# Openings with all three key chunks of batch 1 ahead of batch 0's scores, and GpSimd as the one that masks tiles 8 and 9

## The chip, the cores and the metric

The kernel runs on one core of a Trainium2 chip. The metric is the device time of one execution in microseconds. Three runs of the kernel before gave 914.12, 917.63 and 918.83 us, median 917.63.

## The reference, cut to what matters

Two layers on `x` (16 batches of 56 tokens, width 128): in each, a gated cross attention to a context of 1500 tokens per batch, then a gated feed forward part. Here only the cross attention matters, with 16 heads of width 8. Layer 0 adds a bias per key; layer 1 adds projection biases and masks keys with an integer mask of 56 x 1500:

```
x = x + tanh(g_xattn[0]) * L0_xattn(layernorm(x), ctx, ctx, key_bias, ...)
x = x + tanh(g_ffn[0])   * L0_ffn(layernorm(x), ...)
x = x + tanh(g_xattn[1]) * L1_xattn(layernorm(x), ctx, ctx, mask, ...)
x = x + tanh(g_ffn[1])   * L1_ffn(layernorm(x), ...)

# L1_xattn
scores = einsum('bhqd,bhkd->bhqk', qh, kh) / sqrt(DK)
scores = where(mask == 0, -1e9, scores)
attn   = softmax(scores, axis=-1)
x      = einsum('bhqk,bhkd->bhqd', attn, vh)
```

## The kernel before

`cross_attention(L)` is called once per layer, `masked` being true for layer 1. A batch's 1500 keys are projected in three chunks of 500 (`keys`, one PSUM bank each) and scored in twelve tiles of 125 keys (`scores`, two PSUM halves in turn). Each key is split into a high part, which ScalarE writes (`high`), and a low part, which VectorE computes from the same PSUM bank and the high part (`low`); SP copies both into `ks` by DMA (`spread_keys`), in twelve transfers per batch. VectorE's `bound` takes the maximum over the finished high part (`kmax`), a small matmul makes a bound of each score from it, `shifts` turns it into rows that SP copies into the queries (`shift_rows`), and `judge` writes a flag that every engine's `exact` reads to choose a path. With these inputs the short path is taken.

ScalarE's `exps` turns one tile's scores into probabilities in one of eight slots of `prob`. `products` multiplies four tiles' probabilities by the values (a quad; three quads per batch) into one PSUM bank; VectorE's `finish` divides and frees that bank, which the next batch's quad 0 waits for (`pv_read`).

The loop runs over the batches, two per turn. Each engine has its instructions in an order written out by hand, twelve steps `kt` per batch, and semaphores join them. At step `kt` TensorE makes the scores of tile kt + 4, at kt 5 to 7 the key chunks of the batch after next, and after kt 3, 7 and 11 the products of quads 0, 1 and 2. From kt 8 on the scores are those of the next batch's tiles 0 to 3.

In layer 1 masked keys are dropped in two ways. For ten of twelve tiles VectorE multiplies the probabilities of two tiles at a time by `keep` (1792 elements per partition, in place), at odd steps, once `exps` of the later tile is done: (4, 5) at kt 1, (6, 7) at kt 3, (8, 9) at kt 5, (0, 1) and (2, 3) of the next batch at kt 9 and 11. At kt 7, where tiles 10 and 11 would come, there is none. For tiles 10 and 11 TensorE adds -1e30 to the dropped scores with two bf16 matmuls per tile ahead of the four score matmuls (`ADDED`, `drop_rows`, `spread_s`). `products` waits for as many masks as its quad needs (`keep_done`). VectorE's other steps in layer 1 are `judge` at kt 2, `low` at kt 3 to 5, `bound` at kt 6, `exact` at kt 7, and `shifts` and `finish` after kt 11. GpSimd only runs `exact`.

The opening, ahead of the loop, handles batch 0's keys, the queries of all batches (`part`, `part_late`: VectorE splits them after ScalarE has rounded them, and they lie in the buffer that later holds `prob`, so `exps` waits for the last of them) and the start of batch 1: key chunks 0 and 1 ahead of batch 0's scores, chunk 2 between scores 2 and 3. Batch 0's last values wait for `low` of chunk 2, as they use its PSUM bank.

Of the kernel before, what the change touches and what calls it, by code (L numbers as in the profile page):

```python
# [16 lines left out]
BF16 = mybir.dt.bfloat16  # L17
I32 = mybir.dt.int32
U32 = mybir.dt.uint32
ALU = mybir.AluOpType  # L20
# [4 lines left out]
B, S, D, H, DH = 16, 56, 128, 16, 8  # L25
SK = 1500
KT, NKT = 125, 12
# [6 lines left out]
GC = HG * QP  # L34
KC = 500
NKC = SK // KC
# [3 lines left out]
QUAD = 4  # L40
NVC = NKT // VC
LAG = 4
NP = 8
ADDED = (10, 11)

# [29 lines left out]
def program(nc, a, out):  # L75
    ctx = ExitStack()
    with ctx:
        def sb(name, shape, dt=F32, scope=ctx):
            return scope.enter_context(nc.sbuf_tensor(name, shape, dt))
# [61 lines left out]
        keep, drop = sb("keep", [KT, NKT, S]), sb("drop", [KT, NKT, S])  # L141
        drop_rows = sb("drop_rows", [S, len(ADDED) * KT], BF16)
        spread_s = sb("spread_s", [S, S], BF16)
        q_scale = sb("q_scale", [128, S])
# [97 lines left out]
        def cross_attention(L):  # L242
            own = ExitStack()
            with own:
                def s(name):
                    return sem(f"L{L}_{name}", own)
# [46 lines left out]
                ks_in = [s(f"ks_in{p}") for p in range(2)]  # L293
                rows_in = [s(f"rows_in{p}") for p in range(2)]
                k_proj, kh_done, kl_done = s("k_proj"), s("kh_done"), s("kl_done")
                v_proj, v_done = s("v_proj"), s("v_done")
# [27 lines left out]
                def after(t, u, k):  # L324

                    return t * 2 + (u + k), (u + k) % 2, t + (u + k) // 2
# [92 lines left out]
                with nc.Block() as block:  # L419
# [59 lines left out]
                    def _(pe):  # L479
                        def keys(n, p, m, c):  # L480

                            if c == 0:
                                pe.wait_ge(ctx_in[p], m * 16 + 16)
                            nc.tensor.matmul(banks[c][:, 0:KC], wkT[:, :], ctx_sb[:, p, KC * c:KC * c + KC],  # L484
                                             start=True, stop=True).then_inc(k_proj, 1)
# [46 lines left out]
                        def scores(n, p, m, kt):  # L532
                            if kt == 0:
                                pe.wait_ge(ks_in[p], m * (16 * 3 * NG) + 16 * 3 * NG)
                                pe.wait_ge(rows_in[p], m * 32 + 32)
                                pe.wait_ge(qs_done, n * HG + HG)
                                pe.wait_ge(ex_done, n + 1)
                            if not (isinstance(n, int) and n == 0 and kt < 2):
                                pe.wait_ge(exp_done, n * NKT + (kt - 1))
                            added = masked and kt in ADDED  # L540
                            if added:
                                at = KT * (kt - ADDED[0])
                                for half in range(2):
                                    nc.tensor.matmul(
                                        scores_ps[0:KT, kt % 2, half, 0:2 * GC].rearrange("k (h c) -> k h c", c=S),
                                        drop_rows[:, at:at + KT],
                                        spread_s[:, :].unsqueeze(1).broadcast_to([S, H // 2, S]),
                                        start=True, stop=False, skip_group_check=True)
                            for g in range(NG):
                                last = nc.tensor.matmul(  # L550
                                    scores_ps[0:KT, kt % 2, g // 2, GC * (g % 2):GC * (g % 2) + GC],
                                    ks[p][:, g, KT * kt:KT * kt + KT], qs[p][:, g, :], start=not added, stop=True,
                                    skip_group_check=added)
                            last.then_inc(s_done, 1)

                        def products(n, p, quad):
# [4 lines left out]
                            if masked:  # L561
                                pairs = (NKT - len(ADDED)) // 2
                                pe.wait_ge(keep_done, n * pairs + min(QUAD * (quad + 1) // 2, pairs))
                            if not masked or QUAD * (quad + 1) > ADDED[0]:
                                pe.wait_ge(exp_done, n * NKT + QUAD * (quad + 1))
# [37 lines left out]
                        pe.wait_ge(ex_read, NKT)  # L603
                        for c in range(2):
                            pe.wait_ge(v_done, c + 1)
                            keys(1, 1, 0, c)
# [7 lines left out]
                        scores(0, 0, 0, 2)  # L614
                        pe.wait_ge(flag_done, 1)
                        keys(1, 1, 0, 2)
                        scores(0, 0, 0, 3)
# [46 lines left out]
                    def _(act):  # L664
# [64 lines left out]
                        absolute(9)  # L729
                        high(1, 1, 0)  # L730
                        high(1, 1, 1)
                        act.wait_ge(parted_late, 4)
# [4 lines left out]
                        exps(0, 0, 2)  # L737
                        high(1, 1, 2)
                        exps(0, 0, 3)
# [29 lines left out]
                    def _(dve):  # L769
# [189 lines left out]
                        exact(0, 0)  # L959
                        for c in range(2):  # L960
                            low(1, 1, c)
                        for f in range(LATE, 9):
                            part_late(f)
                        low(1, 1, 2)
                        dve.wait_ge(abs_done, 2)
# [9 lines left out]
                        def body(t, u, nxt, nxt2):  # L975
# [3 lines left out]
                            for kt in range(NKT):  # L979
                                if masked and kt % 2 and (kt + LAG) % NKT not in ADDED:  # L980
                                    if kt + LAG < NKT:
                                        mask(b, u, kt + LAG - 1)
                                    elif nxt:
                                        mask(n, p, kt + LAG - 1 - NKT)
# [25 lines left out]
                    def _(pool):  # L1010
# [17 lines left out]
                        exact(0)  # L1028

                        def body(t, u, nxt, nxt2):  # L1030
                            if nxt:
                                exact(after(t, u, 1)[0])
                        batches(pool, body)

# [34 lines left out]
        def self_attention(own_masks):  # L1069
# [3 lines left out]
            with own:  # L1073
# [3 lines left out]
                def s(name):  # L1077
                    return sem("sa_" + name, own)
# [27 lines left out]
                with nc.Block() as block:  # L1106
# [6 lines left out]
                    def _(pool):  # L1113
# [27 lines left out]
                        pool.tensor_scalar(mask_f[:, :], mask_f[:, :], 1.0, None, ALU.add).then_inc(mk, 1)  # L1141
                        pool.tensor_copy(spread_s[:, :], ident[0:S, 0:S])
                        folded, n, step = mask_i[:, :].bitcast(F32), SK, 2
                        while n > 1:
# [16 lines left out]
                        pool.tensor_scalar(mask_f[:, :], mask_f[:, :], row_none[:, :], None, ALU.max).then_inc(mk, 1)  # L1161
                        pool.wait_ge(mk, step + 2)
                        pool.tensor_scalar(drop_rows[:, :], mask_f[:, KT * ADDED[0]:KT * ADDED[0] + len(ADDED) * KT],
                                           BIG, -BIG, ALU.mult, ALU.add)

# [691 lines left out]
```

## Time and profile before

| what | value |
|---|---|
| runs shown, median (lowest to highest) | 917.63 us (914.12 to 918.83) |
| the profiled execution | 916.66 us, its span 914.9 us |
| busy, share of the span | TensorE 85%, VectorE 64%, ScalarE 59%, GpSimd 6% |
| layer 0's cross attention | about 15 to 345 us |
| layer 0's feed forward | about 345 to 520 us |
| layer 1's cross attention | about 525 to 863 us |
| layer 1's feed forward | 871 us to the end |
| mean granted clock of TensorE | 0.911; 0.50 from 550 to 560 us, 1.00 from 562 to 857 us |

The profile is one execution. Its timeline gives each instruction's start and length; an idle stretch of the engine ahead of it stands in brackets with what ended it. Times are microseconds from the start of the span. The stages follow one another, each layer's work needs the sum that the one before leaves, so a stage that gets shorter brings the later ones forward. DVE is VectorE, ACT ScalarE, POOL GpSimd, PE TensorE; "L855" is line 855 of the kernel.

### The profile page before, as it was taken

What the parts mean: (1) busy time and instruction counts of PE and PEld (TensorE: products, weight loads), DVE (VectorE), ACT (ScalarE), POOL (GpSimd) and SP (SyncE); (2) the same over time, 40 slices, a digit from 0 to 9 for tenths busy, and PEclk for the clock granted to TensorE, in tenths of its full rate; (3) what the DMA queues carried; (4) which work ended last, traced back from release to release, by engine and by line L of the source; (5) the groups of instructions that cost most, each with busy time, mean ns of one, the idle gap of its engine ahead of it and who ended that gap; (6) DMA issues with size and microseconds to landing.
All of it is one profiled execution on the core that took longest, in us unless ns stands there. A gap on an engine that the chain in (4) does not pass through costs nothing. (4 is left out here: it accounts for less than half of the span.)

```text
span 914.9 us, 26143 instructions
## 1 busy us (share of the span) xinstructions
PE 777.7 (85%) x9955; PEld 589.2 (64%) x9956; DVE 587.4 (64%) x1163; ACT 541.3 (59%) x744; POOL 56.0 (6%) x54
## 2 busy tenths in 40 slices
PE   3788999999999874676999688999999999999724
PEld 1476778777877773345666446777777777767613
DVE  6544555555554425783444676878888888887786
ACT  2765677667766643343222256787877778787422
POOL 5100000000000000920000000000000000000040
PEclk9899999999999996556799887999999999999965
DMA  3496767775777600000111145677765777754000
GB/s 118 102 216 143 172 147 173 188 177 135 180 191 168 132 11 15 1 1 14 33 52 34 74 102 136 150 171 166 180 144 135 164 166 178 164 135 104 1 23 21
DMA packets 34710, 105.66 MB, mean 115 GB/s; under 512 B 11443, under 2 KB 17584, under 8 KB 34664
## 3 DMA queue, kind: packets, MB, share of 16 engines
q1 hardware_dynamic: 29768, 80.46, 40.0%
q10 hardware_dynamic: 4896, 24.58, 8.7%
q8 instruction: 29, 0.48, 0.2%
q14 instruction: 17, 0.14, 0.1%
HBM read 30.59 MB, written 0.46 MB: 34 GB/s over the span
## 5 line engine op out<-in xcount | busy, mean ns | idle before, releaser
L550 PE MATMUL scores_ps<-qs,ks 128*125 128x224 f32 x1536 | 279.0, 308 | 24.6 <-ACT L_prob L682 19.2
L550 PEld LDWEIGHTS scores_ps<-qs,ks 128*125 128x125 f32 x1536 | 202.8, 191 | 89.6 <-issue 47.0
L682 ACT ACTIVATE L_prob<-scores_ps,L_key_bias 125x896 f32<-125x896 f32 x192 | 187.3, 1010 | 82.8 <-PE scores_ps L550 81.3
L682 ACT ACTIVATE L_prob<-scores_ps 125x896 f32<-125x896 f32 x192 | 173.0, 917 | 69.0 <-PE scores_ps L550 66.3
L855 DVE TENSOR_TENSOR L_prob<-L_prob,keep 125x1792 f32<-125x1792 f32 x80 | 159.8, 2017 | 28.2 <-ACT L_prob L682 27.1
L572 PE MATMUL low_ps<-L_prob,v_sb 125*18 125x112 f32 (+1 forms) x6144 | 166.3, 260 | 1.7 <-ACT L_prob L682 0.7
L572 PEld LDWEIGHTS low_ps<-L_prob,v_sb 125*18 125x18 f32 (+1 forms) x6144 | 142.4, 99 | 13.1 <-issue 2.4
L490 PE MATMUL low_ps<-wvT_sb,ctx_sb 128*125 128x128 f32 x768 | 122.0, 284 | 1.3 <-DVE k_low L773 1.3
L484 PE MATMUL low_ps<-ctx_sb,wkT_sb 128*128 128x500 f32 x192 | 108.0, 653 | 14.2 <-DMA ctx_sb<-ctxT 5.2
L490 PEld LDWEIGHTS low_ps<-wvT_sb,ctx_sb 128*125 128x125 f32 x768 | 99.9, 191 | 13.4 <-issue 11.6
L880 DVE COPY v_sb<-low_ps 125x512 f32<-125x512 f32 x45 | 31.2, 692 | 58.9 <-PE low_ps L490 56.1
L773 DVE SCALAR_TENSOR_TENSOR k_low<-low_ps,k_high 128x500 fp32r<-128x500 f32 x48 | 32.6, 679 | 55.5 <-ACT k_high L671 55.5
L1500 PE MATMUL scores_ps<-hT,moe_w 128*128 128x448 f32 x128 | 52.3, 565 | 0.7 <-PEq L1391 0.7
L778 DVE TENSOR_REDUCE L_kmax<-k_high 128x1 f32<-128x1500 f32 x30 | 51.2, 1705 | 0.0
L1529 ACT ACTIVATE moe_act_a<-scores_ps 128x448 f32<-128x448 f32 x32 | 17.4, 544 | 52.0 <-PE scores_ps L1500 52.0
L484 PEld LDWEIGHTS low_ps<-ctx_sb,wkT_sb 128*128 128x128 f32 x192 | 32.2, 206 | 23.9 <-issue 10.2
L773 DVE SCALAR_TENSOR_TENSOR k_low<-low_ps,bk_sb,k_high 128x500 fp32r<-128x500 f32 x48 | 35.2, 732 | 16.9 <-ACT k_high L669 16.7
L1544 DVE TENSOR_TENSOR moe_hid<-moe_act_a,scores_ps 128x448 f32<-128x448 f32 x32 | 19.9, 621 | 34.3 <-ACT moe_act_a L1529 34.3
L1500 PEld LDWEIGHTS scores_ps<-hT,moe_w 128*128 128x128 f32 x128 | 23.5, 198 | 25.4 <-issue 17.2
L669 ACT ACTIVATE k_high<-low_ps,bk_sb 128x500 fp32r<-128x500 f32 x48 | 32.5, 678 | 7.0 <-PE low_ps L484 7.0
L671 ACT ACTIVATE k_high<-low_ps 128x500 fp32r<-128x500 f32 x48 | 28.4, 592 | 11.2 <-PE low_ps L484 11.1
L862 DVE TENSOR_SCALAR L_o_other<-low_ps,pair_sel 128x112 f32<-128x112 f32 x32 | 10.7, 334 | 35.4 <-PE low_ps L572 33.3
(268 smaller groups left out, 744.4 us busy)
## 6 DMA issues: line engine op xcount, KB each, us to landing
ks<-k_high SPq DMA_DIRECT2D x256, 187.5 KB, 4.1
ctx_sb<-ctxT ACTq DMA_DIRECT2D x32, 750.0 KB, 7.7
ks<-k_low SPq DMA_DIRECT2D x128, 187.5 KB, 7.6
moe_w<-w SPq DMA_DIRECT2D x24, 128.0 KB, 2.1
qs<-L_sh_hi SPq DMA_DIRECT2D x32, 3.5 KB, 5.8
qs<-L_sh_lo SPq DMA_DIRECT2D x32, 3.5 KB, 5.9
x_sb<-x SPq DMA_DIRECT2D x1, 448.0 KB
out<-x_sb SPq DMA_DIRECT2D x1, 448.0 KB
```

The source lines that it names most:

```text
L484: nc.tensor.matmul(banks[c][:, 0:KC], wkT[:, :], ctx_sb[:, p, KC * c:KC * c + KC], start=True, stop=True).then_inc(k_proj, 1)
L490: last = nc.tensor.matmul(banks[c][0:KT, D * j:D * j + D], ctx_sb[:, p, KT * kt:KT * kt + KT], wvT[:, :], start=True, stop=True)
L550: last = nc.tensor.matmul(scores_ps[0:KT, kt % 2, g // 2, GC * (g % 2):GC * (g % 2) + GC], ks[p][:, g, KT * kt:KT * kt + KT], qs[p][:, g, ...
L572: last = nc.tensor.matmul(out_bank[GD * g:GD * g + m, 2 * S * r:2 * S * r + 2 * S], v_flat[:, p, at:at + m], prob[:, slot_of(p, kt), h:h + ...
L669: nc.scalar.activation(dst, src, ACT.Identity, bias=cols["bk1"][:, :]).then_inc(kh_done, 1)
L671: nc.scalar.activation(dst, src, ACT.Copy).then_inc(kh_done, 1)
L682: nc.scalar.activation(prob[:, slot_of(p, kt), :, :].rearrange("k (a h) s -> k a (h s)", a=2), scores_ps[0:KT, kt % 2, :, 0:2 * GC], ACT.E ...
L773: nc.vector.scalar_tensor_tensor(k_low[:, p, cc], banks[c][:, 0:KC], cols["bk1"][:, :] if masked else 0.0, k_high[:, p, cc].bitcast(F32), ...
L778: nc.vector.tensor_reduce(kmax[:, :], k_high[:, p, :].bitcast(F32), AX.X, ALU.max, apply_absolute_value=True).then_inc(kmax_done, 1)
L855: nc.vector.tensor_tensor(two, two, keep[:, kt:kt + 2, :].unsqueeze(2) .broadcast_to([KT, 2, H, S]), ALU.mult).then_inc(keep_done, 1)
L880: nc.vector.tensor_copy(v_sb[:, p, VC * c:VC * c + VC, :, 0:TW // 2].rearrange("k t g d -> k (t g) d"), banks[c][0:KT, 0:VC * D].rearrange ...
L1500: last = nc.tensor.matmul(scores_ps[:, i % 2, k, 0:HALF], w12[:, p, k, 128 * hh:128 * hh + 128], hT[:, HALF * hf:HALF * hf + HALF], start= ...
```

## The change

Two things. In the openings of both layers all three key chunks of batch 1 (TensorE's `keys`, ScalarE's `high`) stand ahead of batch 0's scores and exponentials, and on VectorE `part_late` stands ahead of the three `low`. In layer 1 the mask matmuls for tiles 10 and 11 go, with the tensors `drop_rows` and `spread_s` that GpSimd filled; GpSimd multiplies tiles 8 and 9 by `keep`, and VectorE multiplies tiles 10 and 11 at kt 7 in place of 8 and 9 at kt 5. Quad 2's products wait for both.

```
-ADDED = (10, 11)
+POOLED = (8, 9)
...
-                            added = masked and kt in ADDED
-                            if added:
...
-                                    nc.tensor.matmul(
-                                        scores_ps[0:KT, kt % 2, half, 0:2 * GC].rearrange("k (h c) -> k h c", c=S),
-                                        drop_rows[:, at:at + KT],
...
+                                pairs = (NKT - len(POOLED)) // 2
                                 pe.wait_ge(keep_done, n * pairs + min(QUAD * (quad + 1) // 2, pairs))
-                            if not masked or QUAD * (quad + 1) > ADDED[0]:
+                                if QUAD * (quad + 1) > POOLED[0]:
+                                    pe.wait_ge(pooled_done, n + 1)
+                            else:
                                 pe.wait_ge(exp_done, n * NKT + QUAD * (quad + 1))
...
-                        for c in range(2):
-                            pe.wait_ge(v_done, c + 1)
+                        for c in range(NKC):
+                            if c < 2:
+                                pe.wait_ge(v_done, c + 1)
+                            else:
+                                pe.wait_ge(flag_done, 1)
                             keys(1, 1, 0, c)
...
                         scores(0, 0, 0, 2)
-                        pe.wait_ge(flag_done, 1)
-                        keys(1, 1, 0, 2)
                         scores(0, 0, 0, 3)
...
-                        high(1, 1, 0)
-                        high(1, 1, 1)
+                        for c in range(NKC):
+                            high(1, 1, c)
...
                         exps(0, 0, 2)
-                        high(1, 1, 2)
                         exps(0, 0, 3)
...
-                        for c in range(2):
-                            low(1, 1, c)
                         for f in range(LATE, 9):
                             part_late(f)
-                        low(1, 1, 2)
+                        for c in range(NKC):
+                            low(1, 1, c)
...
-                                if masked and kt % 2 and (kt + LAG) % NKT not in ADDED:
+                                if masked and kt % 2 and (kt + LAG) % NKT not in POOLED:
...
+                        def mask(n, p):
+                            kt = POOLED[0]
+                            pool.wait_ge(exp_done, n * NKT + (kt + 2))
+                            two = prob[:, slot_of(p, kt):slot_of(p, kt) + 2, :, :]
+                            nc.gpsimd.tensor_tensor(two, two, keep[:, kt:kt + 2, :].unsqueeze(2)
+                                                    .broadcast_to([KT, 2, H, S]), ALU.mult).then_inc(pooled_done, 1)
...
                             if nxt:
                                 exact(after(t, u, 1)[0])
+                            if masked:
+                                mask(t * 2 + u, u)
```

## Rows read from the trace of the kernel before

**Rows 1.** busy time by stage: core, start:end, length, then busy us per engine

```profile
560.00:860.00 300.00, 289.69 (x4365) 222.76 (x4368) 249.97 (x314) 232.12 (x335) 0.00 (x0) 1.00 0.64 149
```

**Rows 2.** timeline of TensorE, one batch: start, length, engine, line, op

```profile
718.93 1.74 PE L572 MATMUL low_ps<-L_prob,v_sb 125*32 125x112 f32 x64
...
724.59 0.59 PE L544 MATMUL scores_ps<-spread_s,drop_rows 56*125 56x448 bf16 x2
...
725.11 0.69 PE L550 MATMUL scores_ps<-qs,ks 128*125 128x224 f32 x4
...
732.59 1.73 PE L572 MATMUL low_ps<-L_prob,v_sb 125*18 125x112 f32 x64
...
738.29 1.74 PE L572 MATMUL low_ps<-L_prob,v_sb 125*32 125x112 f32 x64
```

**Rows 3.** timeline of ScalarE, the same batch

```profile
723.94 0.93 ACT L682 ACTIVATE L_prob<-scores_ps 125x896 f32<-125x896 f32 x1
...
725.11 0.68 ACT L669 ACTIVATE k_high<-low_ps,bk_sb 128x500 fp32r<-128x500 f32 x1
...
725.84 0.92 ACT L682 ACTIVATE L_prob<-scores_ps 125x896 f32<-125x896 f32 x1
...
726.69 0.68 ACT L669 ACTIVATE k_high<-low_ps,bk_sb 128x500 fp32r<-128x500 f32 x1
```

**Rows 4.** timeline of VectorE, the same batch and the one before

```profile
709.06 0.73 DVE L773 SCALAR_TENSOR_TENSOR k_low<-low_ps,bk_sb,k_high 128x500 fp32r<-128x500 f32 x1
709.71 1.71 DVE L778 TENSOR_REDUCE L_kmax<-k_high 128x1 f32<-128x1500 f32 x1
711.57 0.25 DVE L781 TENSOR_SCALAR L_bound_in<-L_q_abs,L_kmax 128x56 f32 x1 [0.15 <-DVE L_kmax L778]
...
722.99 2.00 DVE L855 TENSOR_TENSOR L_prob<-L_prob,keep 125x1792 f32<-125x1792 f32 x1
...
726.48 2.02 DVE L855 TENSOR_TENSOR L_prob<-L_prob,keep 125x1792 f32<-125x1792 f32 x1
...
732.80 3.96 DVE L855 TENSOR_TENSOR L_prob<-L_prob,keep 125x1792 f32<-125x1792 f32 x2 [1.63 <-ACT L_prob L682]
```

**Rows 5.** timeline of GpSimd, whole span

```profile
369.76 2.08 POOL L1135 TENSOR_TENSOR y_sb<-y_sb,bo_sb 128x896 f32<-128x896 f32 x1
...
381.38 1.51 POOL L1148 TENSOR_TENSOR mask_i<-mask_f 56x750 f32<-56x750 f32 x1
...
877.81 2.03 POOL L1607 TENSOR_SCALAR bit_w_f<-bit_w_f,bit_w_inv 128x512 f32<-128x512 f32 x1 [5.96 <-DVE bit_w_inv L1713]
```

**Rows 6.** timeline of VectorE beside GpSimd's work, 355 to 397 us

```profile
370.44 2.01 DVE L1309 TENSOR_TENSOR sa_k_blk<-low_ps,blk 128x1792 f32<-128x1792 f32 x1
...
381.74 2.10 DVE L1335 TENSOR_TENSOR sa_p<-sa_p,sa_row_inv 128x896 f32<-128x896 f32 x1
```

**Rows 7.** timelines of VectorE and TensorE, batch 15 of layer 1

```profile
852.33 5.89 DVE L855 TENSOR_TENSOR L_prob<-L_prob,keep 125x1792 f32<-125x1792 f32 x3
...
857.34 3.26 PE L572 MATMUL low_ps<-L_prob,v_sb 125*18 125x112 f32 x128
```

**Rows 8.** timelines of TensorE and ScalarE, opening of layer 1

```profile
542.91 3.27 PE L484 MATMUL low_ps<-ctx_sb,wkT_sb 128*128 128x500 f32 x4 [2.26 <-DVEq L848]
...
547.02 1.28 ACT L682 ACT_TABLE_LOAD   x1
...
550.08 1.73 ACT L682 ACTIVATE L_prob<-scores_ps 125x896 f32<-125x896 f32 x2 [1.78 <-DVE L_q_parts L908]
...
551.05 1.18 PE L550 MATMUL scores_ps<-qs,ks 128*125 128x224 f32 x4 [3.67 <-ACT L_prob L682]
...
555.47 2.92 PE L490 MATMUL low_ps<-wvT_sb,ctx_sb 128*125 128x128 f32 x12 [0.73 <-DVE k_low L773]
```

**Rows 9.** timeline of TensorE, opening and third batch of layer 0

```profile
45.60 1.57 PE L490 MATMUL low_ps<-wvT_sb,ctx_sb 128*125 128x128 f32 x12 [0.58 <-DVE k_low L773]
...
75.50 1.82 PE L484 MATMUL low_ps<-ctx_sb,wkT_sb 128*128 128x500 f32 x2 [1.49 <-DMA ctx_sb<-ctxT]
```

More of the change, by code:

```diff
@@ L141, in program @@
         keep, drop = sb("keep", [KT, NKT, S]), sb("drop", [KT, NKT, S])
-        drop_rows = sb("drop_rows", [S, len(ADDED) * KT], BF16)
-        spread_s = sb("spread_s", [S, S], BF16)
         q_scale = sb("q_scale", [128, S])
@@ L294, in cross_attention @@
                 rows_in = [s(f"rows_in{p}") for p in range(2)]
+                pooled_done = s("pooled_done")
                 k_proj, kh_done, kl_done = s("k_proj"), s("kh_done"), s("kl_done")
@@ L539, in scores @@
                                 pe.wait_ge(exp_done, n * NKT + (kt - 1))
-                            added = masked and kt in ADDED
-                            if added:
-                                at = KT * (kt - ADDED[0])
-                                for half in range(2):
-                                    nc.tensor.matmul(
-                                        scores_ps[0:KT, kt % 2, half, 0:2 * GC].rearrange("k (h c) -> k h c", c=S),
-                                        drop_rows[:, at:at + KT],
-                                        spread_s[:, :].unsqueeze(1).broadcast_to([S, H // 2, S]),
-                                        start=True, stop=False, skip_group_check=True)
                             for g in range(NG):
@@ L551, in scores @@
                                     scores_ps[0:KT, kt % 2, g // 2, GC * (g % 2):GC * (g % 2) + GC],
-                                    ks[p][:, g, KT * kt:KT * kt + KT], qs[p][:, g, :], start=not added, stop=True,
-                                    skip_group_check=added)
+                                    ks[p][:, g, KT * kt:KT * kt + KT], qs[p][:, g, :], start=True, stop=True)
                             last.then_inc(s_done, 1)
@@ L561, in products @@
                             if masked:
-                                pairs = (NKT - len(ADDED)) // 2
+                                pairs = (NKT - len(POOLED)) // 2
                                 pe.wait_ge(keep_done, n * pairs + min(QUAD * (quad + 1) // 2, pairs))
-                            if not masked or QUAD * (quad + 1) > ADDED[0]:
+                                if QUAD * (quad + 1) > POOLED[0]:
+                                    pe.wait_ge(pooled_done, n + 1)
+                            else:
                                 pe.wait_ge(exp_done, n * NKT + QUAD * (quad + 1))
@@ L1141, in _ @@
                         pool.tensor_scalar(mask_f[:, :], mask_f[:, :], 1.0, None, ALU.add).then_inc(mk, 1)
-                        pool.tensor_copy(spread_s[:, :], ident[0:S, 0:S])
                         folded, n, step = mask_i[:, :].bitcast(F32), SK, 2
@@ L1161, in _ @@
                         pool.tensor_scalar(mask_f[:, :], mask_f[:, :], row_none[:, :], None, ALU.max).then_inc(mk, 1)
-                        pool.wait_ge(mk, step + 2)
-                        pool.tensor_scalar(drop_rows[:, :], mask_f[:, KT * ADDED[0]:KT * ADDED[0] + len(ADDED) * KT],
-                                           BIG, -BIG, ALU.mult, ALU.add)
                     @block.tensor
```

## The prediction, made before the changed kernel ran

> **What bounds the kernel now.** I read the stages first. From 560 to 860 us layer 1 works through its sixteen batches, and TensorE is busy 289.7 of 300 us at the full granted clock, VectorE 250, ScalarE 232 [rows 1]. So in this stage TensorE's queue sets the pace, and GpSimd is idle. The timeline of TensorE then gives one batch: the first products of two successive batches start at 718.93 and 738.29, a period of 19.36 us. Inside it stand two mask steps: the one for tile 10 starts at 724.59, its scores at 725.11, so a step holds the queue for 0.52 us, and the two hold it 1.04 us [rows 2]. The reader should see that no idle time is noted beside these rows: what leaves this queue is gained, until another wait takes its place.
>
> **Layer 1's loop: what the change removes.** 14 batches (0 to 13) have the full body. Without mask steps TensorE would reach quad 2's products of a batch 1.04 us earlier: at 731.55 where the trace has 732.59 [rows 2]. The period could fall to 18.32 us.
>
> **What it adds and moves.** VectorE still makes five mask multiplies per batch, but the one at kt 5 (tiles 8, 9) goes and one at kt 7 (tiles 10, 11) comes. In VectorE's order it now stands behind the third `low` and `bound`, that is behind the 1.71 us reduction for `kmax`. Quad 2's products wait for it. Its chain, on the clock of the batch shown: ScalarE's `high` of chunk 1 starts at 725.11 and lasts 0.68, the exponential of tile 10 starts at 725.84 right behind its scores, `high` of chunk 2 follows at 726.69 [rows 3]. With the mask step gone the scores come 0.52 earlier, but ScalarE itself is free only about 0.16 earlier; so `high` of chunk 2 starts at 726.53 and ends at 727.21. VectorE, which has no mask in the way any more (before, 726.48 to 728.50), makes `low` at 727.24, `kmax` 0.65 later (709.06 to 709.71) at 727.89, and `bound_in` 1.86 behind that (709.71 to 711.57) at 729.75; the mask of tiles 10 and 11 starts 0.15 later, at 729.90, and needs 2.0 us (3.96 for two): 731.9 [rows 4]. TensorE is there at 731.55. I add 0.06 for the wake-up, an estimate: between TensorE and ScalarE it is 0.03 (the scores end at 725.80, the exponential starts at 725.84) [rows 2, 3]. So a **new wait of about 0.4 us** stands ahead of quad 2's products, and the period is 18.32 + 0.41 = 18.73. Queued behind the waiting products are the next batch's values and scores, so the wait is paid in full. The gain is 19.36 - 18.73 = 0.63 per batch, 14 x 0.63 = **9 us**. Bounds: no wait (14 x 1.04 = 14.6 us) and a wait twice as long (about 3 us).
>
> Behind the moved mask VectorE still has the masks of the next batch, `shifts` and `finish`, which frees the bank for the next quad 0. `exact` at kt 7 used to stand open ahead of the mask at 732.80; it is register work, which now runs under the mask of tiles 10 and 11, so I cost it at nothing; uncovered it is at most the 1.63 us that VectorE idles there now [rows 4], and quad 0's products, which need the two masks and `finish`, would be late next.
>
> **GpSimd's multiply.** It is not in the trace; it has 1792 elements per partition with two SBUF inputs. Nearest rows: `y_sb + bo`, the same operation with a broadcast input, 896 elements in 2.08 us, hence 4.16 us; the fold of 750 elements, 1.51 us, hence 3.6 us; the far end, a two-step scalar operation of 512 elements in 2.03 us, hence 7.1 us [rows 5]. I take 4.1, the row with the same operation and a broadcast. It can start when the exponential of tile 9 is done (723.94 + 0.93 = 724.87) [rows 3], and VectorE's mask of tiles 6 and 7 ends near 725.0 [rows 4]. So it ends near 729.1, well ahead of 731.55. `exact` for the next batch stands before it on GpSimd's queue, but waits only for a flag that kt 2 sets.
>
> **Do the two engines block each other?** One row says that they can: VectorE's multiply of two SBUF operands, 896 elements, takes 2.10 us at 381.74, while GpSimd's fold of 381.38 runs until 382.89; by its rate in the mask (1792 elements in 2.02) it should take 1.0. It waited for GpSimd's end. The multiply at 370.44, with one operand in PSUM, ran beside GpSimd's 2.08 us and took 2.01 for 1792 elements, not stretched [rows 4 to 6]. So in the steady state `low` (PSUM) goes on beside GpSimd, and the mask of tiles 10 and 11 at 729.9 finds it free, with 0.8 us to spare. If `kmax`, a reduction of one SBUF operand, is not stretched either, the lock costs nothing there.
>
> In the **last two batches** nothing covers it: there is no `low` or `kmax`, so VectorE wants its last mask soon after the exponentials, while GpSimd holds the operands. In batch 15 three masks run back to back from 852.33, the first two of them (kept) to 856.26, and quad 2's products start 1.63 into the row of 857.34, at 858.97 [rows 7]. New: batch 14 ends about 0.2 late by the same reckoning (with VectorE's chain 0.8 late), GpSimd starts when the second mask is over, near 857.05, ends at 861.1, VectorE's mask of 10 and 11 at 863.1: quad 2 starts about **4.2 us** later than before. Bounds 0 and 6 us.
>
> **The openings.** In layer 1's, chunk 2 of batch 1's keys stood behind `scores` of tile 2, which waited 3.67 us for ScalarE; then its `high`, then `low`, and only at 555.47 did the last values start. ScalarE's first exponential, at 550.08, waited for the late query parts on VectorE, which stood behind two `low` [rows 8]. New: two chunks took 3.27 us from 542.91, so three end near 547.8; `high` 0.68 and the table load 1.28 bring the first exponential to 549.8, practically where it was; two exponentials (1.73) end at 551.5, one group of scores later (about 1.0 at the lower clock) the values start at 552.5, not 555.47: 3.0 us. After that idle time TensorE runs at the lower of its two levels (1.2 GHz): four score matmuls take 1.18 us at 551.05, against 0.69 in the loop, where the granted clock is 1.00 [rows 1, 2, 8]. With about 1.7 us idle in place of 3.67 the upper level should come back sooner, which I put at 1 us (0 to 2.5). Sum **4.0**, bounds 2.5 and 5.5. SP's key copies for batch 1 start some 6 us sooner, in a stretch where DMA is idle, and the first shift rows are no longer queued behind them.
>
> In layer 0 the same steps lead to the values at 45.60. Later a wait for the context load costs 1.49 us at 75.50 [rows 9]; a load that is asked for sooner may still land no sooner, so part may be given back. I take **3.2**, bounds 1.5 and 7 (the latter if the wait and the cold stretch behind it go).
>
> The removed `spread_s` and `drop_rows` on GpSimd lie in a stage that ends on other engines: nothing.
>
> **Sum.** Against the profiled execution's 916.66: - 3.2 - 4.0 - 9.0 + 4.2 = 904.7. The median of the runs shown is 1.0 above that execution, so 905.6.
>
> **Rivals.** *No new wait*: ScalarE or VectorE runs earlier than reckoned and quad 2 never waits. Then 14.6 in place of 9: 900. For it: the wait is a difference of 0.4 between long chains. *Gain half lost*: the wait is 0.8, or GpSimd's multiply takes 5 us or so, or the openings' gain stops at a DMA: 911 to 913. *The lock decides, slower*: GpSimd's multiply runs longer than 4.9 us (729.9 - 725.0), so that VectorE's mask waits for it in each batch. At 5.5 us all gain is gone (14 x 0.6 from this, some 2 us more in the tail); at the far row's 7.1 us the period is 18.73 + 2.2 = 20.9, the loop loses 22, and the time is about 940. Against it: no two-operand row of GpSimd that ran undisturbed is that slow. A still harder form is that GpSimd's 4.1 us stop every read of VectorE: `low`, `kmax` and the mask then stand behind 729.1 and the mask ends 2.6 later, the period is 21.4 and the time about 941; the unstretched row at 370.44 speaks against it. The Trainium skill, Perfetto Trace Analysis, section "Optimizing Scalar/DVE Operations", warns in this sense that the two engines share a read port and moving work between them "might not help"; the stretched row agrees that there is a lock, the unstretched one that it does not hold for a PSUM operand.
>
> **How the numbers follow.** Forecast 0.47, no new wait 0.15, half lost 0.2, slower 0.14, rest 0.04. The range must hold the first three: 897 (no wait, openings at their better ends) to 915. About 0.5% (4.6 us) is what a measurement can tell from no change; of the "half lost" cases most lie just past it. Faster 0.74, within 0.5% 0.12, slower 0.14.
>
> **What would show it.** TensorE's row of quad 2's products carries a wait of 0.3 to 0.5 us released by VectorE's mask; the period is 18.7; GpSimd's multiply shows 4.1 us x16 and starts right behind the exponential of tile 9; VectorE's mask rows stay at 2.02 except in the last two batches, where they are stretched or late by 2 to 4 us; the values of the openings start near 42.5 and 552.5. I am wrong if GpSimd's rows are over 5 us, if the mask rows of the middle batches are stretched, or if ScalarE's exponentials become the wait that TensorE shows.

## The result, and the profile after

| | kernel before | changed kernel |
|---|---|---|
| first comparison, median (lowest to highest) | 917.9 us (914.12 to 918.83) | 902.51 us (897.1 to 906.31) |
| ratio, 95% interval | | 0.984 (0.9807 to 0.9873) |
| again, beside three of the experiments | 917.33 us | 905.0 us; 0.9856 (0.9822 to 0.9889) |
| profiled execution, span | 914.9 us | 902.0 us |

Faster by 12 to 15 us, with 905.6 forecast. Executions of this kernel scatter by 8 us or so, so parts smaller than that are read stage by stage from several traces, and ratios carry their intervals.

In the stretch from 560 to 860 us of the changed kernel (busy time by stage, columns as in [rows 1]; it now also holds some 10 us of what follows the batches) GpSimd has work and TensorE no longer fills the stretch; the clock is 0.97 there:

```profile
560.00:860.00 300.00, 268.54 (x4235) 220.64 (x4234) 254.32 (x323) 220.28 (x321) 61.80 (x17) 0.97 0.61 142
```

One batch in the middle, from TensorE's timeline, and the line of the waits between 565 and 835 us (total, times, longest), which answer to [rows 2]:

```profile
702.52 1.74 PE L563 MATMUL low_ps<-L_prob,v_sb 125*32 125x112 f32 x64
...
707.15 1.10 PE L483 MATMUL low_ps<-ctx_sb,wkT_sb 128*128 128x500 f32 x2 [0.23 <-ACT v_sb L667]
707.70 0.99 PE L540 MATMUL scores_ps<-qs,ks 128*125 128x224 f32 x4
708.52 1.01 PE L483 MATMUL low_ps<-ctx_sb,wkT_sb 128*128 128x500 f32 x2
...
715.54 1.73 PE L563 MATMUL low_ps<-L_prob,v_sb 125*18 125x112 f32 x64 [0.72 <-DVE L_prob L846]
...
721.23 1.74 PE L563 MATMUL low_ps<-L_prob,v_sb 125*32 125x112 f32 x64
```

```profile
PE low_ps L563 <- DVE L_prob L846: 9.5, 14, 0.7
```

The period is 18.71 us (702.52 to 721.23), and the predicted new wait is there in 14 batches. VectorE's timeline (it answers to [rows 4]) and GpSimd's, and below them the group of GpSimd's 16 multiplies (busy us, mean ns of one, idle time before them):

```profile
710.79 0.74 DVE L764 SCALAR_TENSOR_TENSOR k_low<-low_ps,bk_sb,k_high 128x500 fp32r<-128x500 f32 x1 [0.63 <-ACT k_high L661]
711.44 1.71 DVE L769 TENSOR_REDUCE L_kmax<-k_high 128x1 f32<-128x1500 f32 x1
713.30 0.25 DVE L772 TENSOR_SCALAR L_bound_in<-L_q_abs,L_kmax 128x56 f32 x1 [0.15 <-DVE L_kmax L769]
713.47 5.89 DVE L846 TENSOR_TENSOR L_prob<-L_prob,keep 125x1792 f32<-125x1792 f32 x3
```

```profile
708.54 4.03 POOL L1025 TENSOR_TENSOR L_prob<-L_prob,keep 125x1792 f32<-125x1792 f32 x1 [14.67 <-ACT L_prob L674]
```

```profile
L1025 POOL TENSOR_TENSOR L_prob<-L_prob,keep 125x1792 f32<-125x1792 f32 x16 | 64.7, 4042 | 344.4 <-ACT L_prob L674 344.4
```

From `low` of the third chunk on VectorE idles for 0.15 us only: maximum, bound, the mask of tiles 10 and 11, the next batch's two masks. GpSimd is done at 712.57, so that mask, from 713.47, finds the operands free.

The last two batches. First busy time by stage, batch 14 and batch 15 up to the output matmuls, of the kernel before and then of the changed one (columns as in [rows 1]):

```profile
835.29:851.69 16.40, 14.85 (x260) 12.15 (x259) 12.74 (x15) 13.22 (x19) 0.00 (x0) 1.00 0.10 20
851.69:864.69 13.00, 8.35 (x214) 6.84 (x213) 9.87 (x13) 4.60 (x6) 0.00 (x0) 0.98 0.01 3
```

```profile
814.80:832.80 18.00, 15.42 (x255) 13.22 (x254) 14.35 (x14) 13.09 (x19) 4.00 (x1) 0.91 0.09 18
832.80:850.46 17.66, 9.04 (x210) 7.54 (x209) 12.40 (x13) 4.46 (x6) 4.24 (x1) 0.77 0.01 2
```

And the timelines of VectorE, GpSimd and TensorE in the changed kernel's tail, answering to [rows 7]:

```profile
822.18 3.96 DVE L846 TENSOR_TENSOR L_prob<-L_prob,keep 125x1792 f32<-125x1792 f32 x1 [2.07 <-ACT L_prob L674]
...
838.67 4.46 DVE L846 TENSOR_TENSOR L_prob<-L_prob,keep 125x1792 f32<-125x1792 f32 x1 [1.27 <-ACT L_prob L674]
```

```profile
820.26 4.00 POOL L1025 TENSOR_TENSOR L_prob<-L_prob,keep 125x1792 f32<-125x1792 f32 x1 [14.11 <-ACT L_prob L674]
837.01 4.24 POOL L1025 TENSOR_TENSOR L_prob<-L_prob,keep 125x1792 f32<-125x1792 f32 x1 [12.75 <-ACT L_prob L674]
```

```profile
821.53 2.91 PE L563 MATMUL low_ps<-L_prob,v_sb 125*18 125x112 f32 x64 [0.60 <-issue]
...
843.19 3.19 PE L563 MATMUL low_ps<-L_prob,v_sb 125*18 125x112 f32 x64 [3.85 <-DVE L_prob L846]
```

VectorE's mask starts beside GpSimd's multiply and takes 3.96 or 4.46 us instead of 2.0; it ends 1.88 us after GpSimd's in both batches (826.14 after 824.26, 843.13 after 841.25). TensorE waits 3.85 us, and the 64 products behind the wait take 3.19 us where the loop has 1.73: the clock has fallen, to 0.50 in their stretch (843.19 to 846.40) and to a mean of 0.77 over that batch.

The openings, from TensorE's timeline: layer 0 (answers to [rows 9]), then layer 1 (to [rows 8]).

```profile
41.98 1.48 PE L489 MATMUL low_ps<-wvT_sb,ctx_sb 128*125 128x128 f32 x12
...
51.44 1.10 PE L483 MATMUL low_ps<-ctx_sb,wkT_sb 128*128 128x500 f32 x2 [1.34 <-DMA ctx_sb<-ctxT]
...
534.89 4.45 PE L483 MATMUL low_ps<-ctx_sb,wkT_sb 128*128 128x500 f32 x6 [2.32 <-DVEq L839]
...
542.33 1.50 PE L540 MATMUL scores_ps<-qs,ks 128*125 128x224 f32 x8 [2.13 <-ACT L_prob L674]
543.68 1.48 PE L489 MATMUL low_ps<-wvT_sb,ctx_sb 128*125 128x128 f32 x12
...
554.31 1.11 PE L483 MATMUL low_ps<-ctx_sb,wkT_sb 128*128 128x500 f32 x2 [2.70 <-DMA ctx_sb<-ctxT]
```

Layer 1's values start 8.8 us after its first keys (543.68 - 534.89), 12.6 before (555.47 - 542.91 [rows 8]); twelve take 1.48 us, not 2.92, so the upper level of the clock is there (granted clock 1.00 in that stretch, 0.50 before). Then a wait of 2.70 us for a context load gives part back, and the keys behind it run slowly again (those of 555.70 take 1.90 us, not 1.01).

### The profile page after: what moved, and what is told of

Same layout as the page of the kernel before. It is cut to its first block and busy times, and to the rows that moved or that the text cites. A ratio compares the mean times of both kernels' runs of the same rounds, so it can differ in the third digit from the quotient of the medians.

```text
span 902.0 us, 26071 instructions
## 1 busy us (share of the span) xinstructions
PE 752.7 (83%) x9891; PEld 583.9 (65%) x9892; DVE 592.3 (66%) x1163; ACT 536.8 (60%) x744; POOL 120.1 (13%) x68
## 5 line engine op out<-in xcount | busy, mean ns | idle before, releaser
L540 PE MATMUL scores_ps<-qs,ks 128*125 128x224 f32 x1536 | 282.0, 310 | 23.0 <-ACT L_prob L674 18.5
L563 PE MATMUL low_ps<-L_prob,v_sb 125*18 125x112 f32 (+1 forms) x6144 | 169.2, 262 | 15.9 <-DVE L_prob L846 13.3
L846 DVE TENSOR_TENSOR L_prob<-L_prob,keep 125x1792 f32<-125x1792 f32 x80 | 163.2, 2072 | 6.7 <-ACT L_prob L674 5.3
L563 PEld LDWEIGHTS low_ps<-L_prob,v_sb 125*18 125x18 f32 (+1 forms) x6144 | 144.5, 100 | 28.4 <-DVE L_prob L846 16.1
L489 PE MATMUL low_ps<-wvT_sb,ctx_sb 128*125 128x128 f32 x768 | 120.1, 281 | 0.0
L1025 POOL TENSOR_TENSOR L_prob<-L_prob,keep 125x1792 f32<-125x1792 f32 x16 | 64.7, 4042 | 344.4 <-ACT L_prob L674 344.4
```

The lines of the kernel that those rows point to most:

```text
L489: last = nc.tensor.matmul(banks[c][0:KT, D * j:D * j + D], ctx_sb[:, p, KT * kt:KT * kt + KT], wvT[:, :], start=True, stop=True)
L540: last = nc.tensor.matmul(scores_ps[0:KT, kt % 2, g // 2, GC * (g % 2):GC * (g % 2) + GC], ks[p][:, g, KT * kt:KT * kt + KT], qs[p][:, g, ...
L563: last = nc.tensor.matmul(out_bank[GD * g:GD * g + m, 2 * S * r:2 * S * r + 2 * S], v_flat[:, p, at:at + m], prob[:, slot_of(p, kt), h:h + ...
L846: nc.vector.tensor_tensor(two, two, keep[:, kt:kt + 2, :].unsqueeze(2) .broadcast_to([KT, 2, H, S]), ALU.mult).then_inc(keep_done, 1)
L1025: nc.gpsimd.tensor_tensor(two, two, keep[:, kt:kt + 2, :].unsqueeze(2) .broadcast_to([KT, 2, H, S]), ALU.mult).then_inc(pooled_done, 1)
```

## The experiments

**Each half alone.** The first is the kernel before with the openings' edits (this is TensorE's; ScalarE's `high` and VectorE's `part_late` move with it), the second has the masks' edits only.

```
-for c in range(2):
-    pe.wait_ge(v_done, c + 1)
+for c in range(NKC):
+    if c < 2:
+        pe.wait_ge(v_done, c + 1)
+    else:
+        pe.wait_ge(flag_done, 1)
     keys(1, 1, 0, c)
```

> The kernel before with the new order of the openings alone, in both layers; the masks stay as they were (VectorE masks tiles 0 to 9, TensorE adds the mask of tiles 10 and 11). Theory A, read off the two traces: the openings give 8.0 us up to layer 1's first key chunks and 3.6 us in layer 1's opening, whatever the masks do, so 11.6 us below the 917.6 us of before: 906 us (904 to 908), with layer 0's first products at about 47 us (50.69 before) and layer 1's first values about 12 us earlier than before. Theory B, the terms as predicted: 3.2 + 4.0 us, so 910.4 us; then the rest of layer 0's gain in the changed kernel's profile was chance of one execution. Both theories: the period of layer 1's batches stays at 19.36 us and the tail at 35.5 us.

> The kernel before with the masks' edits alone (GpSimd multiplies tiles 8 and 9, VectorE the others, no mask matmuls); the openings stay as they were. Theory A, read off the two traces: the 14 looped batches give 8.9 us and the last two batches take back 7.5, so 1.4 us below before: 916 us (915 to 918), that is, no change that can be told; period 18.7 us, tail (from the first products of batch 14 to the output tiles) about 43 us. Theory B, the terms as predicted (9.0 given, 4.2 taken back): 912.8 us. Layer 0 and layer 1's opening as in the kernel before.

Openings alone: 910.57 us against 917.64, ratio 0.9929 (0.99 to 0.9957), 7 us. Masks alone: 912.4 us, 0.9953 (0.9925 to 0.998), 5 us. Both lie at theory B, the terms as predicted (910.4 and 912.8), rather than at what one pair of profiles had given (906 and 916), for the masks only just: their interval is 1.8 to 6.9 us, and theory A had 1.4. Their product, 0.988, lies within the second comparison's interval, just above the first's. The halves' own profiles keep to the parts: with the masks alone the period is 18.71 us and the two last batches are as long as in the changed kernel (822.53 to 858.02, 35.5 us, where the kernel before has 29.4); with the openings alone they are 29.40. Which of the openings' two moves gives the time, the earlier chunk 2 or the earlier `part_late`, was not tried apart.

**One layer's opening.** As the first, but in layer 0 only.

```
-for c in range(NKC):
+for c in range(2 if masked else NKC):
```

> The kernel before with the new order of the opening in layer 0 alone; layer 1's opening and masks stay. Theory A, as predicted: layer 0's part is 3.2 us of the openings' 7.1 and layer 1's the rest: ratio 0.9965, 914 us. Theory B, read off the profiles (batch 4 of layer 0 starts its products 5.5 us earlier on average with the new order): 5 us or more, ratio 0.9945 or below, 912 us, and layer 1's opening is worth 2 us.

913.15 us against 917.44, ratio 0.9952 (0.9926 to 0.9978): 4.4 us with an uncertainty of 2.4, between the theories and unable to choose. The profiles do better together: in layer 0 the products of batch 4 start at 124.0 us on average over the ten profiles with the new order (122.3 to 128.6) and at 129.0 over the three with the old one (127.8 to 129.9); by batch 15 the difference is 3.7 us (321.4 against 325.1). Layer 1's part, from there to the products of layer 1's batch 2, is 270.1 us in the five profiles with the new openings, the new masks and VectorE's order of the changed kernel, and 273.9 in the one with the new masks and the old openings: 3.9 us. With the old masks it is 272.6 with the new opening of layer 1 (the openings alone) and 275.9 and 274.8 without it: 2.7 us. The five differ by up to 2.4 us among themselves, so 3.9 and 2.7 can't be told apart.

**The tail without GpSimd.** The changed kernel, with the last two batches masked by VectorE alone; then with these two masked as in the kernel before, mask matmuls included. The diff is the first one's: VectorE's condition, then GpSimd's.

```
-if masked and kt % 2 and (kt + LAG) % NKT not in POOLED:
+if masked and kt % 2 and ((kt + LAG) % NKT not in POOLED or not nxt2):
...
-if masked:
+if masked and nxt2:
     mask(t * 2 + u, u)
```

> The changed kernel, but in the last two batches of layer 1 VectorE masks tiles 8 and 9 too and GpSimd nothing. Theory A: the tail lost its 7.5 us because VectorE's mask of tiles 10 and 11 starts beside GpSimd's multiply and ends 1.9 us after it, and the waits let the clock fall; so without GpSimd there the stretched rows of 3.96 and 4.46 us go back to 2.0, the 64 products to 1.73 us each, and the tail to 36 or 37 us: 902.5 less 6 to 7 gives 896 us (895 to 898). Theory B: without mask matmuls VectorE is the bound of the last two batches, whoever masks tiles 8 and 9 (its mask of 8 and 9 now stands ahead of its mask of 10 and 11): the tail keeps 41 us or more, 900 to 903 us.

> The changed kernel, with the last two batches of layer 1 masked as in the kernel before (TensorE adds the mask of tiles 10 and 11, VectorE masks tiles 0 to 9, GpSimd nothing). In the last two batches masked by VectorE alone, without mask matmuls, batch 14 kept its 18 us and its lower clock and the time fell by some 2 us only. Theory A: what the tail lost is the mask matmuls themselves, which filled TensorE's waits for the last exponentials and kept the upper clock, and VectorE's masks behind them; with both back the distance from batch 14's first products to the output matmuls goes from 35.7 to 29.4 us: 6 us less than the changed kernel, 896 us. Theory B: the tail's loss comes from the shorter period ahead of it (TensorE busier or less so before batch 14): it stays at 33 us or more, and the time at 900 us or above.

VectorE alone: 900.17 us, 0.9823 (0.979 to 0.9857), by time not to be told from the changed kernel's 0.984 and 0.9856; between batch 14's first products and the output matmuls 33.1 us (818.42 to 851.55) instead of 35.7. By its rows theory B: VectorE's four masks in a row keep TensorE waiting, as the timelines of VectorE and TensorE show (up to the output's last write it is 39.7 us, between the theories' 37 and 41):

```profile
836.96 7.83 DVE L846 TENSOR_TENSOR L_prob<-L_prob,keep 125x1792 f32<-125x1792 f32 x4
...
844.84 2.65 PE L563 MATMUL low_ps<-L_prob,v_sb 125*18 125x112 f32 x64 [1.98 <-DVE L_prob L846]
```

With the old masks in the last two batches: **898.22 us**, 0.9788 (0.9746 to 0.9829), beside 905.0 for the changed kernel on the same chip: 6.8 us, theory A, though the two intervals just overlap. The stretch is 29.4 us again, where the changed kernel's two profiles have 35.7 and 34.4; by the stages' busy time:

```profile
819.69:836.09 16.40, 14.83 (x260) 12.14 (x259) 12.41 (x14) 13.21 (x19) 0.00 (x0) 1.00 0.10 21
836.09:849.08 12.99, 8.35 (x213) 6.83 (x212) 9.85 (x13) 4.58 (x6) 0.00 (x0) 0.95 0.01 3
```

This version has the lowest median of all.

**The clock in batch 14, and the changed kernel again.** The mask matmuls are back in the last two batches, though VectorE and GpSimd multiply there too.

```
+added = masked and kt in ADDED and isinstance(n, int) and n >= B - 2
```

> The changed kernel, with the mask matmuls of tiles 10 and 11 added again in the last two batches only, though VectorE and GpSimd still multiply all tiles there: the matmuls are work without need. Theory A (the clock): they fill TensorE's two waits of 0.6 us ahead of the second quad's products of batch 14, these take 1.73 us again and not 2.91 or 3.19, and batch 14 takes about 16.5 to 17 us and not 18.0; the wait of 3.85 us in batch 15 for VectorE's mask stays. In all 1 to 2 us less than the changed kernel. Theory B (VectorE and GpSimd set both batches): batch 14 keeps 18 us, and the matmuls cost up to 1 us.

> The changed kernel again, so that the next three are set beside it on one chip. 902.5 us by the first runs (a ratio of 0.984 to before); if the openings alone (ratio 0.993) and the masks alone (0.995) add up, 907 us (ratio 0.988). Anything between says that the two halves are independent.

904.12 us (0.9868) and 905.0 (0.9856): no difference that can be told. In the first, batch 14 takes 16.40 us, but in the changed kernel's second profile it does too (818.05 to 834.45), without any matmul added; its products of quad 1 in batch 14 run at the upper level, and only batch 15's wait and its slow products stay:

```profile
824.79 1.73 PE L563 MATMUL low_ps<-L_prob,v_sb 125*18 125x112 f32 x64 [0.60 <-issue]
...
845.21 3.19 PE L563 MATMUL low_ps<-L_prob,v_sb 125*18 125x112 f32 x64 [3.99 <-DVE L_prob L846]
```

And the kernel with layer 0's opening alone, which has the mask matmuls, shows a batch 14 of 18.01 us (828.73 to 846.74). So whether the clock falls in batch 14 changes from one execution to the next, by 1.6 us; that the mask matmuls hold it up is not shown.

**GpSimd twice.** Its multiply is done twice in each batch.

```
 nc.gpsimd.tensor_tensor(two, two, kept, ALU.mult).then_inc(pooled_some, 1)
+pool.wait_ge(pooled_some, n + 1)
+nc.gpsimd.tensor_tensor(two, two, kept, ALU.mult).then_inc(pooled_done, 1)
```

> The changed kernel with GpSimd's multiply of tiles 8 and 9 done twice in every batch (the factors are 0 and 1, so the second changes nothing); only the second releases the products. It holds GpSimd until about 8.1 us after the exponential of tile 9 instead of 4.1, so that VectorE's mask of tiles 10 and 11, which starts 4.9 us after it, begins beside it. Theory A (a lock: VectorE's multiply of two tiles waits for GpSimd's to end): VectorE's mask ends some 2 us after GpSimd's second multiply, the third quad's products wait about 3 us longer, period 18.7 to about 21.9 us, in all some 45 us more: 945 us (935 to 955). Theory B (no lock, the products alone wait for GpSimd): about 1.1 us more in each batch, 918 us (915 to 922). Theory C (all VectorE reads wait for GpSimd): over 960 us.

982.38 us, in a single execution. By its time that is theory C, by its rows theory A, only dearer. GpSimd, VectorE and TensorE in one batch:

```profile
748.11 4.03 POOL L1026 TENSOR_TENSOR L_prob<-L_prob,keep 125x1792 f32<-125x1792 f32 x1 [15.91 <-ACT L_prob L674]
752.22 4.00 POOL L1028 TENSOR_TENSOR L_prob<-L_prob,keep 125x1792 f32<-125x1792 f32 x1
```

```profile
748.98 0.74 DVE L764 SCALAR_TENSOR_TENSOR k_low<-low_ps,bk_sb,k_high 128x500 fp32r<-128x500 f32 x1 [0.79 <-ACT k_high L661]
...
751.01 1.71 DVE L769 TENSOR_REDUCE L_kmax<-k_high 128x1 f32<-128x1500 f32 x1
752.87 3.40 DVE L772 TENSOR_SCALAR L_bound_in<-L_q_abs,L_kmax 128x56 f32 x1 [0.15 <-DVE L_kmax L769]
756.19 5.88 DVE L846 TENSOR_TENSOR L_prob<-L_prob,keep 125x1792 f32<-125x1792 f32 x3
```

```profile
758.26 2.27 PE L563 MATMUL low_ps<-L_prob,v_sb 125*18 125x112 f32 x64 [3.87 <-DVE L_prob L846]
```

`low` (one operand in PSUM) and `kmax` (one SBUF operand) run beside GpSimd at their usual 0.74 and 1.71 us. The short `bound_in`, 0.25 us elsewhere, takes 3.40 and ends with GpSimd's second multiply (756.22); the mask stands behind it. The products wait 3.87 us, 3.15 more than in the changed kernel, as theory A has it. But the period goes from 18.71 to 23.9 (598.96 to 885.43 in 12 batches), 5.2 more: most of the other 2 us stand where the clock has fallen behind the wait (granted clock 0.69 from 758.26 to 761; 64 products 2.27 us, not 1.73, and 1.22 for values that take 0.70 in the changed kernel).

**The maximum behind the mask.** In the changed kernel `bound` moves from kt 6 to kt 7 (the diff), and in a second version to kt 8, which reads (8, 8). `exact`, the reading of the flag, is at the end of kt 7.

```
-JUDGE_AT, LOW_AT, KMAX_AT, VEXACT_AT = (4, 2), (5, 3), (8, 6), (8, 7)
+JUDGE_AT, LOW_AT, KMAX_AT, VEXACT_AT = (4, 2), (5, 3), (8, 7), (8, 7)
```

> The changed kernel with VectorE's key maximum and bound moved behind its mask of tiles 10 and 11 (from step 6 of a batch to step 7). Theory A: the third quad's products wait 0.72 us because that mask stands behind low, maximum and bound_in on VectorE, and their end sets the period of 18.71 us; moved, the mask starts when GpSimd's multiply of tiles 8 and 9 ends, about 0.9 us earlier, the wait goes and the period falls to 18.0 to 18.2: 7 to 10 us less in 14 batches, 893 to 896 us. Theory B: the maximum and bound_in, then ahead of the mask of the next batch's tiles 0 to 3, hold up the next batch's first products by as much as the wait was: period 18.6 to 18.8, no change against the changed kernel.

> The changed kernel with VectorE's key maximum and bound at step 8 of a batch instead of 6, that is behind its mask of tiles 10 and 11 and behind the reading of the flag for the exact path, which is issued while that mask runs. Moved to step 7 they stood between the mask and the reading, VectorE then idled 1.8 us after bound_in, and the time was 941 us. Theory A (that idle time was the reading of the flag, uncovered): at step 8 it is covered again, the time falls back from 941 to within 5 us of the changed kernel (900 to 910 us), period 18.4 to 19 us, with VectorE's mask of tiles 10 and 11 ending about 1.9 us after GpSimd's multiply. Theory B (the order mask, maximum, bound itself costs the time, through GpSimd's hold on VectorE): it stays at 935 us or more.

At kt 7: 941.68 us, ratio 1.026 (1.0219 to 1.03), worse than either theory. Timelines of VectorE and TensorE:

```profile
714.83 2.86 DVE L846 TENSOR_TENSOR L_prob<-L_prob,keep 125x1792 f32<-125x1792 f32 x1
...
719.47 0.25 DVE L772 TENSOR_SCALAR L_bound_in<-L_q_abs,L_kmax 128x56 f32 x1 [0.15 <-DVE L_kmax L769]
721.56 3.96 DVE L846 TENSOR_TENSOR L_prob<-L_prob,keep 125x1792 f32<-125x1792 f32 x2 [1.84 <-issue]
```

```profile
717.99 1.73 PE L563 MATMUL low_ps<-L_prob,v_sb 125*18 125x112 f32 x64
721.35 0.70 PE L489 MATMUL low_ps<-wvT_sb,ctx_sb 128*125 128x128 f32 x4 [1.63 <-DVEq L839]
...
727.03 1.74 PE L563 MATMUL low_ps<-L_prob,v_sb 125*32 125x112 f32 x64 [1.57 <-DVEq L859]
```

The wait ahead of quad 2's products is gone (717.99), but two others come: 1.63 us for the increment with which `exact` reports (L839) and 1.57 for the one with which `finish` frees the bank (L859). Behind the short `bound_in` VectorE idles 1.84 us while its sequencer reads the flag; in the changed kernel it does this under a mask of 2.0 us.

At kt 8: 908.87 us, 0.9913 (0.9881 to 0.9946), theory A; VectorE and TensorE there:

```profile
716.90 0.25 DVE L772 TENSOR_SCALAR L_bound_in<-L_q_abs,L_kmax 128x56 f32 x1 [0.15 <-DVE L_kmax L769]
717.07 3.95 DVE L846 TENSOR_TENSOR L_prob<-L_prob,keep 125x1792 f32<-125x1792 f32 x2
```

```profile
722.53 1.74 PE L563 MATMUL low_ps<-L_prob,v_sb 125*32 125x112 f32 x64 [1.34 <-DVEq L859]
```

The idle time is gone, so it was the flag. Yet the period is 19.34 (703.19 to 722.53), above what theory A gave: quad 0's products now wait for `finish`.

**No mask on tiles 10 and 11.** The kernel before with `added = False`: its output lacks the mask of these tiles.

> The kernel before without the mask matmuls of tiles 10 and 11, so the output lacks the mask of these two tiles; nothing takes their place. It prices a mask step with no new wait beside it. Theory A (0.71 us a step, read off the changed kernel, where the stretch from the first key chunk to the second quad's products is 1.42 us shorter): the period of layer 1's batches falls from 19.36 to 17.9 us, 20 us in 14 batches, 897 us, unless the tail loses its clock as in the changed kernel (then up to 4 us more). Theory B (0.52 us, as predicted): period 18.3 us, 903 us. Theory C (VectorE's chain ahead of the next batch, or ScalarE's, sets a floor): 18.5 us or more.

907.22 us, 0.9882 (0.9845 to 0.9919); period 18.81 us (694.57 to 713.38) and 18.85 on average. Theory C. TensorE's row of quad 0's products, and VectorE's of the two masks ahead of `finish`:

```profile
713.38 1.74 PE L572 MATMUL low_ps<-L_prob,v_sb 125*32 125x112 f32 x64 [0.80 <-DVEq L868]
```

```profile
707.91 3.96 DVE L855 TENSOR_TENSOR L_prob<-L_prob,keep 125x1792 f32<-125x1792 f32 x2 [1.09 <-ACT L_prob L682]
```

L868 is `finish`. Without that wait of 0.80 the batch would be 18.01, so a mask step is worth 0.68 us of TensorE's queue ((19.36 - 18.01) / 2). But VectorE's work at the change of batches, which has itself waited 1.09 us for ScalarE's exponentials, holds the period there, even though masking tiles 10 and 11 costs no engine anything.

## Why the prediction was right, and where its steps were not

**The sum.** 905.6 forecast, 902.5 and 905.0 measured. By halves: the openings 7.2 forecast, 7 measured; the masks 4.8 (9.0 less 4.2), 5 measured, with an interval of 1.8 to 6.9. That the sum came so close is in part luck: the tail, below, took back 1.6 to 3.3 us more than forecast. Read from the rows, the masks give 9 us in the loop at best, less 5.8 to 7.5 in the tail, so 1 to 3; the rest of the 5 is not accounted for and lies within the scatter.

**The loop: right, and its two wrong terms cancel.** Period 18.73 forecast, 18.71 measured; the 13 periods from batch 1's first products to batch 14's take 243.95 us (570.85 to 814.80) instead of 252.86: 8.9 less, with 9.0 forecast for 14. Of these 8.9, 13 x 0.65 = 8.5 are the steady period; the first periods differ between executions, and in the other five profiles with this loop the 13 take 245.3 to 247.1. VectorE's chain was right to 0.02 us: the mask of tiles 10 and 11 starts 10.97 us after quad 0's products by the prediction (729.90 - 718.93), 10.95 in the trace (713.47 - 702.52). The step that failed is "a step holds the queue for 0.52 us". From key chunk 1 to chunk 2 TensorE takes 1.37 us now (707.15 to 708.52). Before, by its timeline, it took 2.08:

```profile
723.56 1.10 PE L484 MATMUL low_ps<-ctx_sb,wkT_sb 128*128 128x500 f32 x2 [0.23 <-ACT v_sb L675]
...
725.64 1.01 PE L484 MATMUL low_ps<-ctx_sb,wkT_sb 128*128 128x500 f32 x2
```

So this step was worth 0.71: scores follow the keys by 0.55 us now, whereas the mask matmul followed them by 1.03 [rows 2] and the scores by 1.55; of this 1.00 the next keys, now 0.82 behind the scores and not 0.53, give 0.29 back. I had read only the distance from the mask matmul to the scores. TensorE is thus 0.3 us earlier at quad 2 and waits 0.72, not 0.41, for a mask that comes when it comes. Where a wait sets the period, a misjudged saving ahead of it costs the forecast nothing.

For the same reason the rival "no new wait" was not to be had at its price: the two moves of the maximum and the kernel without masks on tiles 10 and 11 all removed that wait, and `finish` then held up the next batch, at 18.8 us or more. The prediction named this as what "would be late next", and did not price it.

**`exact` under the mask: right, its bound short.** It costs nothing in the loop; its price uncovered, "at most the 1.63 us", came out as 1.84 when the cover was taken away.

**GpSimd and the lock: right in the loop.** 4.1 us forecast, 4.04 measured, 16 times; VectorE's masks there are not stretched, and `kmax` is not either. The rival in which all of VectorE's reads stop is refuted by the rows of `low` and `kmax` in the doubled multiply. Whether the loop needs GpSimd at all was not tried: in the batch shown VectorE is busy 16.5 of 18.71 us, and one more mask takes 2.0.

**The tail: the mechanism right, the size short.** +4.2 forecast; from batch 14's first products to the output the changed kernel's profile has +7.5 us (42.94 against 35.46), its second +5.8. In batch 15 quad 2's products start 10.4 us after quad 0's (832.80 to 843.19) where the prediction's reckoning of before gives 7.3: 3.1 of the 4.2, sooner than forecast, since VectorE's chain is not 0.8 us late there: its first mask starts 0.65 us after quad 0's products (833.45 - 832.80), as before (852.33 - 851.69). What the step left out is what the wait does to the clock: the same 64 products take 1.5 us more. Another 1.6 is batch 14, which some executions have and others not. The output's last part takes 1.2 us more (7.28 from the first output matmul to the last write, 6.06 before); that the wait does this is not shown, as with the old masks in the last two batches, without the wait, it is 7.20. Of batch 15's wait, 1.9 us go when VectorE masks alone, and the rest only when the mask matmuls come back.

**The openings: right in sum.** Layer 1: 4.0 forecast, 3.9 or 2.7 in the profiles; the values started 3.8 us sooner after the keys, where 3.0 had been reckoned, and in the profile shown a later wait for a context load gave back what the clock's return had brought. Layer 0: 3.2 forecast; 4.4 timed, with an uncertainty of 2.4, and 3.7 to 5.0 in the profiles, so rather too small. Values at 41.98 (42.5 forecast). Its profile alone, with 7.6 us, would have misled: executions differ by some us in layer 0, with waits for the context loads that fall differently.

## What to carry to other kernels

When a saving on the busiest engine meets a wait, reckon the waiting chain with care, and then the chain behind it: the saving here was 1.4 us a batch, 0.65 came through, and neither of two reorderings got at the rest, since `finish`, the other end of VectorE's chain, stood close behind. A loop's steady state is a poor guide for its last turns: where the cover of `low` and `kmax` ends, the same move cost 5 to 7 us, and keeping the old form for two of sixteen batches made the best version. Two profiles of kernels that scatter by 8 us don't price their parts; a run of each half in several rounds does, to 2 or 3 us.

## What the hardware showed that I had not expected

- VectorE's multiply of two SBUF operands, begun beside GpSimd's, ends 1.88 or 1.89 us after it: 826.14 and 843.13 in the tail, and 717.69 after 715.80 where the maximum was moved to kt 7, although these masks started 1.9, 1.7 and 3.1 us into GpSimd's run. It waits to GpSimd's end and then runs at its usual rate. The Trainium skill, "SBUF — State Buffer", section "SBUF: two separate sides", describes an exclusive lock that an instruction holds for its whole run, against a VectorE operation with two SBUF inputs; these rows agree, and those of `low` and `kmax` show who is spared.
- The lock also takes a tiny operation: `bound_in`, 56 elements, 0.25 us alone, 3.40 us beside GpSimd, with everything queued behind it.
- A wait of 3.85 us on TensorE near the end costs more than itself: the next 64 products go from 1.73 to 3.19 us, at a granted clock of 0.50.
- Behind a short instruction VectorE's reading of a flag and its branch leave 1.84 us of idle time; behind a 2.0 us one none.
